# Two residual convolution layers over 16 images: the next image's first chunks moved beside the statistics, the inverse transforms moved beside the second layer

### What does this kernel compute?

```
x: (16, 32, 256, 256) float32
# layer 0
g  = groupnorm(x, 16 groups)
d  = 1x1 conv of [g, g(h+1)-g, g(w+1)-g] with conv_w + conv_b
f  = irfft2( modes 32x32 (top and bottom) of rfft2(g), mixed over channels by w1, w2 )
x  = x + d + f
# layer 1
x  = x + conv3x3(groupnorm(x, 16 groups), weight, padding 1) + bias
```

### What does the change do?

There are two `gi` buffers, two `scc`, and two `xe` buffers for the first four chunks (`EC`) of an image; `x1` holds the other twelve. TensorE runs layer 0 of chunks 3 to 15 of image b, then chunks 0 to 2 of image b+1 with the two statistics matmuls between them, then layer 1 of image b with the four inverse transforms of image b+2 after its chunks 2, 5, 8 and 11. The other engines follow this order; ScalarE prepares chunks 0 to 3 of the next image before the statistics and 4 to 6 late in layer 1. One semaphore, `freed`, counts all releases of PSUM slots. In layer 0 the inverse-W matmuls now open the accumulation, then `lwr`, then those that read `mid`. VectorE still does both shifted copies. Images are unrolled in pairs.

```diff
-        x1 = sb("x1", [P, H // J, W], F32)
+        x1 = sb("x1", [P, GC * (NC - EC), W], F32)
+        xe = [sb(f"xe{i}", [P, GC * EC, W], F32) for i in range(2)]
-        gi = sb("gi", [P, H, C], F16)
+        gi = [sb(f"gi{i}", [P, H, C], F16) for i in range(2)]
...
         @block.scalar
...
+            def body(b, par, more, inverts):
+                for k in range(EC + RING - 1, NC):
+                    produce(0, b, k, par)
+                if more:
+                    scales(b + 1, 1 - par)
+                    for k in range(EC):
+                        produce(0, b + 1, k, 1 - par)
                 act.wait_ge(mean_out, 2 * b + 2)
...
+                for k in range(NC):
+                    produce(1, b, k, par)
+                    if inverts and k - 3 in INV:
+                        invert(b + 2, INV.index(k - 3), par)
+                    if more and 12 <= k < 15:
+                        produce(0, b + 1, k - 8, 1 - par)
...
         @block.vector
...
-            def statistics(b, meanwhile):
+            def statistics(b, more, meanwhile):
...
+                if more:
+                    skew(0, b + 1, 2)
                 dve.wait_ge(mean_in, 2 * b + 1)
...
+            def body(b, par, more, inverts):
+                for k in range(EC - 1, NC):
+                    evacuate(0, b, k, par)
+                    row_statistics(b, k, par)
                     if k + RING - 1 < NC:
                         skew(0, b, k + RING - 1)
+                    elif more and k < NC - 1:
+                        skew(0, b + 1, k + RING - 1 - NC)
+                    if inverts and k == 2 * EC:
+                        constant_mode(b + 2)
+
+                def first_of_next():
+                    if more:
+                        evacuate(0, b + 1, 0, 1 - par)
+                        skew(0, b + 1, 3)
+
+                statistics(b, more, first_of_next)
                 nc.vector.memset(mid[1][64:128, :, 0, :], 0.0).then_inc(edged, 1)
                 for k in range(RING - 1):
+                    if more and k + 1 < EC - 1:
+                        evacuate(0, b + 1, k + 1, 1 - par)
                     skew(1, b, k)
                 for k in range(NC):
+                    evacuate(1, b, k, par)
...
                         skew(1, b, k + RING - 1)
+                    elif more and k < NC - 1:
+                        skew(0, b + 1, k + 4 - (NC - RING + 1))
+                    if inverts and k in INV:
+                        invert(b + 2, INV.index(k), par)
+                    if more and k < EC - 1:
+                        row_statistics(b + 1, k, 1 - par)
...
         @block.tensor
...
+            def body(b, par, more, inverts):
+                for p in range(2 * EC - 2, 2 * NC):
+                    layer0(b, p, par)
+                for p in range(2 * EC - 2 if more else 0):
+                    layer0(b + 1, p, 1 - par)
+                    if p in (1, 2):
+                        mean(b, p - 1)
+                if not more:
+                    for i in range(2):
+                        mean(b, i)
                 for p in range(2 * NC):
+                    layer1(b, p)
+                    if inverts and p % 2 and p // 2 in INV:
+                        invert(b + 2, INV.index(p // 2))
```

More of the change, by code:

```diff
@@ L65 @@
 NP = 3
-NQD = NC // RING
 IP = 4
-PER = NC + IP + NC
+EC = 4
+INV = (2, 5, 8, 11)
 SH = 128.0
@@ L689, in images @@
         sc0 = sb("sc0", [P, B, 2], F32)
-        scc = sb("scc", [P, 2], F32)
+        scc = [sb(f"scc{i}", [P, 2], F32) for i in range(2)]
         sc1 = sb("sc1", [P, 2], F32)
@@ L708, in images, with place, rows, start_load @@
         x_in = [sem(f"x1_in{i}") for i in range(2)]
+        xe_in = [sem(f"xe_in{i}") for i in range(2)]
         gm_in = sem("gm_in")
-        def rows(t, b, kq, j):
-            return t[b].rearrange("c (h k g j) w -> j c h k g w", j=J, g=2 * GC, k=2)[:, :, kq, j]
-        def start_load(sp, b, kq, j):
+        def place(par, k, count=1, parts=slice(0, P)):
+            if k < EC:
+                return xe[par][parts, GC * k:GC * (k + count)]
+            return x1[parts, GC * (k - EC):GC * (k - EC + count)]
+        def rows(t, b, m):
+            return t[b].rearrange("c (m g j) w -> j c m g w", j=J, g=2 * GC)[:, :, m]
+        def start_load(sp, b, par, m):
             for r in range(J):
-                sp.dma_start(x1[32 * r:32 * r + 32, bass.ds(4 * GC * kq + 2 * GC * j, 2 * GC), :],
-                             rows(x, b, kq, j)[r]).then_inc(x_in[j], 16)
+                sp.dma_start(place(par, 2 * m, 2, slice(32 * r, 32 * r + 32)), rows(x, b, m)[r]
+                             ).then_inc(xe_in[m] if m < 2 else x_in[m % 2], 16)
         def load_modes(sp, b):
@@ L726, in first_loads @@
             load_modes(sp, 0)
-            for j in range(2):
-                start_load(sp, 0, 0, j)
+            for m in range(2):
+                start_load(sp, 0, 0, m)
         setup(nc, cw, cb, w3, b3, t_inv_h, t_inv_w, mats, gmax, stat_d, win, mid, ih, iw, lw0, lwr, lw1,
               sc0, eps, b3p, dc, q, ps_s, first_loads)
-        h_out = sem("hn_out")
+        h_out = [sem("hn_out0"), sem("hn_out1")]
         hi_out = sem("win_hi")
@@ L753, in images, with is_, unit, made @@
         norm_out = sem("norm3_out")
+        stepped = sem("stepped")
         block = ctx.enter_context(nc.Block())
-        def skews(a, slot):
+        def is_(b, value):
+            return isinstance(b, int) and b == value
+        def unit(kind, b, k):
+            if kind == "inv":
+                c = k if is_(b, 0) else k - 29 if is_(b, 1) else INV[k] + k - 44
+            elif kind == 0 and k < EC - 1:
+                c = k + 4 if is_(b, 0) else k - 12
+            elif kind == 0:
+                c = k + 8 - (4 if is_(b, B - 1) else 0)
+            else:
+                c = 20 + k if is_(b, B - 1) else 27 + k + (0 if is_(b, B - 2) else sum(i < k for i in INV))
+            return 36 * b + c, 2 * (c % NP)
+        def made(a, b, k):
+            if a == 1:
+                c = 16 + k if is_(b, B - 1) else 20 + k + max(0, k - 12)
+            elif k >= EC + RING - 1 or is_(b, 0):
+                c = k
+            else:
+                c = k - 16 if k < EC else 2 * k - 7
+            return 32 * b + c, c % 2
+        def skews(a, k):
+            slot = k % RING
             g0 = GC * slot
-            r = [(mid[a][0:64, :, g0:g0 + GC, :], win[a][0:64, :, g0:g0 + GC, :])]
+            i = 1 if a == k == 0 else 0
+            r = [(mid[a][0:64, :, g0 + i:g0 + GC, :], win[a][0:64, :, g0 + i:g0 + GC, :])]
             if slot < RING - 1:
@@ L765, in skews, with turns @@
             return r
[L767 to L773, removed]
+        def turns(eng, body):
+            for b in range(2):
+                body(b, b, True, True)
+            with eng.Fori(1, B // 2 - 1) as h:
+                for par in range(2):
+                    body(2 * h + par, par, True, True)
+            body(B - 2, 0, True, False)
+            body(B - 1, 1, False, False)
         @block.sync
@@ L779, in step_over, with load @@
                 sp.sem_inc(stepped, 1)
[L781 to L789, removed]
+            def load(b, par, m):
+                if m < 2:
+                    wait(sp, xe_in[m], 64 * b)
+                    step_over()
+                    wait(sp, o_st[m], 64 * (4 * (b - 2) + 1))
+                else:
+                    wait(sp, x_in[m % 2], 64 * (3 * b + (m - 2) // 2))
+                    step_over()
+                    wait(sp, o_st[m % 2], 64 * (4 * (b - 1) + m // 2 + 1))
+                start_load(sp, b, par, m)
@@ L790, in store @@
+            def store(b, par, m):
+                sp.wait_ge(freed, unit(1, b, 2 * m + 1)[0] + 1)
                 step_over()
                 for r in range(J):
[L792 to L802, removed]
+                    sp.dma_start(rows(out, b, m)[r], place(par, 2 * m, 2, slice(32 * r, 32 * r + 32))
+                                 ).then_inc(o_st[m % 2], 16)
@@ L803, in body @@
+            def body(b, par, more, inverts):
+                load(b, par, NC // 2 - 1)
+                if inverts:
+                    sp.wait_ge(inv_ps, IP * (b + 2))
+                    load_modes(sp, b + 2)
                 sp.wait_ge(skewed[0], NC * b + NC)
                 sp.dma_start(mid[0][0:32, :, 0:1, :], win[0][96:128, :, GR - 1:GR, :]).then_inc(below0, 16)
[L806 to L822, removed]
+                for m in range(NC // 2):
+                    store(b, par, m)
+                    if inverts and m in (1, 2):
+                        load(b + 2, par, m - 1)
+                    if more and m > 2:
+                        load(b + 1, 1 - par, m - 1)
@@ L823, in _ @@
+            load(0, 0, 2)
+            load(0, 0, 3)
+            sp.wait_ge(inv_ps, IP)
+            load_modes(sp, 1)
+            for m in range(4, 7):
+                load(0, 0, m)
+            for m in range(2):
+                load(1, 1, m)
```

(187 more changed lines are left out.)

91 lines of the change are left out of this document (38 added, 53 removed).

### What did one profiled run look like?

The page is one execution under the profiler, slowest core; times in us unless marked ns, Lnnn a source line. Parts: engine busy times, 40 slices in busy tenths (PEclk is TensorE's granted clock), DMA queues, the critical chain, the costliest instruction groups (busy, mean ns, idle before and its releaser), DMA issues.

```text
span 3619.8 us, 101141 instructions
## 1 busy us (share of the span) xinstructions
PE 2814.3 (78%) x40520; PEld 1815.1 (50%) x40520; DVE 2808.9 (78%) x5744; ACT 2141.7 (59%) x2593; POOL 1632.6 (45%) x648
## 2 busy tenths in 40 slices
PE   3777777733258988889898988889898978989897
PEld 3666666632225454535455453535445453545445
DVE  7999999935387868687877868687787868687785
ACT  5888888858645554555555465455555455555554
POOL 4777777710133443434343443434343343434343
PEclk9777777765579999899999999999999989999998
DMA  6666666537552553708163452808264361807344
GB/s 198 201 202 201 203 204 201 179 66 137 102 105 71 124 129 66 177 18 193 34 161 87 108 142 53 189 11 188 53 142 110 85 159 36 193 20 174 77 112 95
DMA packets 491650, 452.86 MB, mean 125 GB/s; under 512 B 45142, under 2 KB 488918, under 8 KB 491223
## 3 DMA queue, kind: packets, MB, share of 16 engines
q1 hardware_dynamic: 491222, 446.36, 49.7%
HBM read 294.73 MB, written 142.61 MB: 121 GB/s over the span
## 4 chain that ended last, share of the span: by engine, by line
issue 33%; POOL 23%; PE 9%; DVE 5%; ACT 1%; POOLq 0%; DVEq 0%; ACTq 0%
POOL im_win L833 23%; PE ps L1082 6%; DVE im_mid L939 2%; DVE im_x L921 1%; PE ps L1047 1%; PE ps L1053 1%; DVE im_bs L926 1%; PE ps L1059 1%; ACT im_gi L866 0%; ACT im_hn L857 0%; POOLq L832 0%; DVE im_gi L903 0%; ACT im_win L860 0%; PE ps L1103 0%; DVE im_x L930 0%
## 5 line engine op out<-in xcount | busy, mean ns | idle before, releaser
L833 POOL TENSOR_TENSOR im_win<-im_hn,im_win 128x1024 f16<-128x1024 f32 (+1 forms) x512 | 1082.2, 2115 | 1512.7 <-ACT im_win L860 1512.7
L1082 PE MATMUL ps<-im_mid,im_lw 128*32 128x512 f16 x9792 | 1044.1, 375 | 224.4 <-DVE im_mid L939 224.4
L1082 PE MATMUL ps<-im_win,im_lw 128*32 128x512 f16 x9216 | 1038.1, 389 | 0.0
L1082 PEld LDWEIGHTS ps<-im_mid,im_lw 128*32 128x32 f16 x9792 | 707.0, 98 | 551.4 <-issue 237.0
L939 DVE COPY im_mid<-im_win 64x2080 f16<-64x2080 f16 (+2 forms) x1152 | 840.5, 739 | 15.3 <-POOL im_win L833 5.8
L258 POOL TENSOR_TENSOR sp_lo<-sp_xt,sp_hi 128x2048 f16<-128x2048 f32 x128 | 522.3, 4080 | 222.4 <-DVE sp_hi L411 184.2
L930 DVE SCALAR_TENSOR_TENSOR im_x<-ps,im_q,im_x 128x1024 f32<-128x1024 f32 x256 | 328.7, 1284 | 365.0 <-PE ps L1082 364.5
L851 ACT ACTIVATE im_hn<-im_x,im_scc 128x1024 f32<-128x1024 f32 x256 | 318.0, 1242 | 475.6 <-PE ps L1059 436.3
L857 ACT ACTIVATE im_hn<-im_x,im_sc 128x1024 f32<-128x1024 f32 x256 | 318.6, 1244 | 448.4 <-PE ps L1082 434.9
L860 ACT CAST im_win<-im_hn 128x1024 f16<-128x1024 f32 (+1 forms) x512 | 537.1, 1049 | 16.3
L1047 PE MATMUL ps<-im_win,im_lw 128*64 128x512 f16 x1536 | 442.8, 398 | 94.2 <-DVE im_mid L939 58.2
(11 more groups left out here) (124 smaller groups left out, 3462.5 us busy)
## 6 DMA issues: line engine op xcount, KB each, us to landing
sp_xt<-in_x_dram SPq DMA_DIRECT2D x128, 1024.0 KB, 5.8
im_x<-in_x_dram SPq DMA_DIRECT2D x512, 256.0 KB, 5.3
out_dram<-im_x SPq DMA_DIRECT2D x512, 256.0 KB, 4.7
modes<-sp_xi SPq DMA_DIRECT2D x256, 32.0 KB, 4.1
modes_scratch<-mx_g SPq DMA_DIRECT2D x16, 512.0 KB, 8.8
im_gm<-modes_scratch SPq DMA_DIRECT2D x32, 256.0 KB, 4.7
mx_w<-in_L_conv_w1r_dram SPq DMA_DIRECT2D x8, 512.0 KB, 5.8
mx_w<-in_L_conv_w1i_dram SPq DMA_DIRECT2D x8, 512.0 KB, 7.9
```

What stands on the lines that cost most here:

```text
L833: nc.gpsimd.tensor_tensor(win[a][:, 1, g0:g0 + GC, X0:X0 + W + 1 - a], hn[n % 2][:, :, 0:W + 1 - a], win[a][:, 0, g0:g0 + GC, X0:X0 + W + ...
L1082: last = nc.tensor.matmul(ps[32 * j:32 * j + 32, bank, W * at:W * (at + count)], lw1[:, wl, j, dx, :], rhs, start=(dx == wl == xl == at == 0),
```

### How long did it take before?

| | |
|---|---|
| time, median of 3 runs | 3625.75 us (3625.28 to 3629.97) |
| the profiled execution: time / span | 3621.61 us / 3619.8 us |
| PE busy | 2814.3 us (78%) |
| DVE busy | 2808.9 us (78%) |
| ACT busy | 2141.7 us (59%) |
| POOL busy | 1632.6 us (45%) |
| mean granted TensorE clock | 0.866 |

### What did the forecast say?

VectorE was taken to bound layer 0 and TensorE layer 1, with two gaps between; 12.3 + 10 + 7 - 7.6 = 21.7 us an image, less 1.7, over fifteen transitions gives 300 us: 3325 us, range 3275 to 3400.

### Faster or slower?

The kernel now needs 2.4% less time.

The changed kernel takes 3538.43 us (median of 4 runs, 3536.1 to 3542.17) against 3626.59 us for the kernel before, timed beside it: a ratio of 0.9755, 95% interval 0.9739 to 0.977. It is faster, by 88 us and not by the 300 us of the forecast; 3538.43 lies outside the range of 3275 to 3400.

What follows compares the result with a forecast made beforehand.

Steps and rivals of the forecast that it cites:

- the 12.3 of the forecast: Layer 0: three chunks fewer an image at 4.09 us each, 12.3 us less.
- the gap at the statistics: Between the last layer-0 statistics and the first layer-1 eviction: from 27.75 us to an estimated 18 us, 10 less an image.
- the step from layer 1 to the next image's layer 0: Last layer-1 eviction to next image's first layer-0 one: from 10.97 us down to one chunk, 7 us less.
- set aside for waits: Over the whole image: 1.7 us taken off the gain of 21.7 us for waits in the tighter order.
- filling both gaps: Image stage: next image's chunks go into the first gap, and further ones prepared before layer 1 ends shrink the second.
- layer 1 would grow by the inverse matmuls alone: Layer 1: inverse matmuls now run in TensorE's own time and add 7.6 us an image.
- fifteen transitions: Image stage: fifteen transitions between images, each 20 us shorter, give 300 us.
- the strongest danger: Layer 1: VectorE misses three-slot PSUM ring every chunk, costing 48 us an image, ending near 4020 us; chance of slower 0.04.

### Why was the prediction wrong?

The direction was right and the size was not: 300 us were forecast and 88 came. An image was to become 20 us shorter and became 6.8 us shorter (means over images 1 to 14). Term by term: layer 0 gave 11.7 us for the 12.3 of the forecast; the gap at the statistics gave 4.6 us for 10; the step from layer 1 to the next image's layer 0 gave 3.8 us for 7; layer 1 grew by 13.2 us for 7.6; and 1.7 us had been set aside for waits. The three terms that failed have separate causes: a load that ScalarE waits for in layer 1 (66 us of the kernel's time when it is issued earlier), VectorE's copies held up by GpSimd at the statistics (74 us when GpSimd's work there is cut short) and the loop's jump back (36 us when the loop is written out). Each was taken away alone on the chip, and then all together. With all three gone the kernel took 3355.4 us, inside the forecast range; but one of the three ways of taking them away leaves out some of GpSimd's work, so that is not the time of a kernel that does all the work.

- **That the change would take an image from 161 to about 141 us by filling both gaps.** The filling works. Layer 0 keeps VectorE's pace of 4.14 us a chunk (49.68 us for 12 steps; 4.09 was forecast) with three chunks fewer, and where the loop does not jump the next image's first eviction follows layer 1's last after 3.9 to 4.0 us, as forecast.
- **That the gap at the statistics would come down to 18 us.** This term was mis-sized: counted from the last layer-0 eviction it was to be 20.6 us and is 25.75. The 18 us were an estimate of what stands in the gap, with no term for one engine slowing another there. GpSimd's subtractions for layer 1's first chunks run at that moment, and the first two shifted copies they meet take 3.17 us together instead of 1.42. In image 3 TensorE then idles for 3.56 and 2.78 us, and its granted clock is 0.56 and 0.58 from 1612 to 1616 us. With GpSimd's subtraction for three chunks an image cut to 16 of 256 columns the gap was 21.06 us and the kernel took 3464.5 us, 74 less than the changed kernel: the largest of the three. Some of this was lost before the change too: the copies in this gap were held up by 1.4 us an image then and by 4.1 us after it. That the other part of the 5.4 us missing from this term is TensorE's idling and its lower clock was not shown by itself. Putting one eviction behind the copies, against a theory that their order was at fault, changed nothing (3544.2 us), since the copies then waited for GpSimd for as long.
- **That layer 1 would grow by the inverse matmuls alone, 7.6 us.** It grew by 13.2 us (59.9 to 73.1). ScalarE works in program order, and layer 0's production of the next image's fifth chunk now stands ahead of layer 1's fourteenth; it waited 5.1 us for a load that SyncE issued only behind the next store. The forecast had no term for what ScalarE's new instructions wait for. With that load issued ahead of the store layer 1 took 68.5 us, 8.6 more than before, and the kernel 3472.4 us, 66 less. The last image that still prepares a next one runs no inverse transforms and still takes 28.9 us from layer 1's 11th to its 16th eviction (28.4 in the mean, 20.6 before the change), so the inverse transforms did not cause it.
- **That every step from layer 1 to layer 0 would cost one chunk, 7 us less than before.** It does cost one chunk, except after images 3, 5, 7, 9 and 11, where the loop over pairs jumps back: there it takes 9.3 to 10.7 us, which makes 2.1 us an image in the mean over images 1 to 14. The forecast had no term for the jump, in which TensorE's branch alone takes 4.5 to 5.2 us. With the loop written out all steps took 3.9 to 4.0 us and the kernel 3502.6 us, 36 less. The other 1.1 us of this term is a reading: the 10.97 us it started from is the longest of the fifteen steps of the kernel before, whose mean over images 1 to 14 is 9.84. The jump was there before the change as well: that kernel's loop jumped back after images 1 to 13, where the step took 9.97 us in the mean, against 8.31 us after image 0 and 8.14 us after image 14, where it did not jump.
- **That fifteen transitions are the whole sum.** The start of the stage was left out: image 1's inverse transforms now stand ahead of image 0's fourth chunk, whose eviction begins at 1080.82 us instead of 1065.10, 15.7 us later. VectorE's timeline of the changed kernel shows them:

```profile
1060.47 1.29 DVE L992 BATCH_NORM_STATS2 im_bs<-im_xe 128x6 f32<-128x512 f32 x2
1063.14 9.93 DVE L971 TENSOR_TENSOR im_gi<-ps,im_gi 64x1024 f16<-64x1024 f32 x8 [1.38 <-ACT im_gi L924]
1074.40 6.39 DVE L1000 COPY im_mid<-im_win 64x2080 f16<-64x2080 f16 x4 [1.34 <-POOL im_win L873]
1080.82 1.28 DVE L985 SCALAR_TENSOR_TENSOR im_xe<-ps,im_q,im_xe 128x1024 f32<-128x1024 f32 x1
```

  This is read from the trace and was not tried by itself.
- **That the strongest danger was VectorE missing the PSUM ring at every chunk of layer 1.** It did not come true: the first eleven evictions of layer 1 take 5.4 us more than before, 1.8 for each of the three inverse transforms among them, and a fourth of the 7.7 us that their matmuls take an image is 1.9. In image 14, which runs none but has the next image's statistics among its evictions, they take 39.26 us, where the mean before the change is 39.27.

The account closes. Fifteen periods between the fourth layer-0 evictions are 154.5 us each against a forecast of 141.25, which is 199 us too much, and the start is 16 us late: 215 us, against the 213 us between 3325 and 3538.

### What carries over to other kernels?

When work is moved into a gap, look up for every engine what the moved instruction itself waits for: in a fixed order a late load holds up all that stands behind it, and one transfer issued ahead of a store instead of behind it was worth 66 us here. A duration read where an engine ran alone is not the one it will have where the change puts it: look at which other engines run there, above all VectorE's copies beside GpSimd. Once the gaps are closed, what they partly hid shows in full: the steps with the loop's jump back were about 1.7 us longer than those without one before the change, and 5.4 to 6.7 us longer after it.

### What did the runs show of the hardware?

- VectorE's 16-bit copies and GpSimd's subtraction get in each other's way. In the changed kernel's image stage a 64x2080 copy takes 0.69 us (median of 633) where no GpSimd span overlaps it; 157 such copies take over 0.9 us, and every one of them ends 0.55 to 0.57 us after the end of a GpSimd subtraction that ran beside it. GpSimd's subtraction takes 2.06 us with no copy beside it at the statistics and 2.48 to 2.53 us with copies beside it, while the eviction from PSUM keeps its 1.28 us. A copy and the subtraction it met (to 1607.24 and 1606.68 us):

```profile
1604.78 2.47 DVE L1000 COPY im_mid<-im_win 64x2080 f16<-64x2080 f16 x1
```

```profile
1604.20 2.48 POOL L873 TENSOR_TENSOR im_win<-im_hn,im_win 128x1024 f16<-128x1024 f32 x1 [0.16 <-ACT im_win L917]
```

  The Trainium skill, in "SBUF — State Buffer", section "SBUF: two separate sides", says that a VectorE operation in a two-port mode and GpSimd take turns on a shared pair of ports as an exclusive lock, the loser being blocked; copies that end only behind GpSimd's work (four in 8.15 us beside three subtractions in 7.47) agree with that. Which mode the copies run in no row says.
- The jump back of the loop costs about 6 us on the path where nothing hides it (9.71 us against 3.95 for the step after image 3). It is TensorE's: its branch takes 4.46 to 5.21 us each of the five times it jumps and 0.08 us when the loop ends, and on the other engines the same branch takes 0.04 to 0.07 us. In the kernel before, TensorE's branch takes 4.4 to 5.2 us at all 13 jumps of its loop and 0.08 us at its end. After image 3 TensorE then stands idle for 3.94 us, and from 1694 to 1698 us its granted clock is 0.54 and 0.60; with the loop written out it is busy throughout at that step, at 1.00. The Trainium skill, in "Advanced Engine Details and Errata", section "Control Flow Timing", has about 108 ns for a compare-and-branch; the branches at the end of this loop stay below that, except TensorE's when it jumps: that takes over forty times as long, and there the measurement decides. Whether that is instructions being fetched was not tried.
- Idle stretches on TensorE are followed by matmuls at half the clock, though not each of them. In the changed kernel, at the statistics of image 3, TensorE stands idle for 2.54 us (to 1593.82), 3.56 us (to 1607.34) and 2.78 us (to 1612.27). The granted clock falls soon after the first and right after the third; after the second, the longest, the matmuls still ran at 1.00. Windows of the changed kernel (engine busy us, then granted clock, DMA share, GB/s):

```profile
1592.00:1594.00 2.00, 0.18 (x2) 0.18 (x3) 1.93 (x5) 0.00 (x0) 0.20 (x1) 1.00 0.00 0
1596.00:1598.00 2.00, 2.00 (x11) 1.08 (x8) 1.99 (x4) 0.26 (x1) 0.00 (x0) 0.50 0.00 0
1602.00:1606.00 4.00, 1.78 (x13) 0.62 (x10) 1.92 (x2) 3.94 (x4) 3.84 (x2) 1.00 0.00 0
1608.00:1610.00 2.00, 1.49 (x28) 0.61 (x20) 1.99 (x3) 1.05 (x1) 2.00 (x2) 1.00 0.00 0
1612.00:1614.00 2.00, 1.73 (x20) 0.65 (x24) 1.61 (x3) 0.00 (x0) 0.00 (x0) 0.56 0.00 0
1614.00:1616.00 2.00, 2.00 (x28) 0.80 (x24) 0.00 (x0) 0.00 (x0) 0.00 (x0) 0.58 0.04 8
1616.00:1618.00 2.00, 2.00 (x44) 0.96 (x36) 1.88 (x2) 1.79 (x2) 0.00 (x0) 1.00 0.00 0
```

  At 0.50, the lower of its two levels (1.2 of 2.4 GHz), TensorE gets through 11 matmuls in 2 us of layer 0, against 15 from 1588 to 1590 us at 1.00; in layer 1 it does 28 at 0.58 and 44 at 1.00. So a wait can cost more than its own length.
